# The first input's turn issued ahead of the later weights, their split behind the scores, and the input statistics after the score sums

## The chip, the cores and the metric

The kernel runs on one core of a Trainium2 chip. The core has five instruction streams that run side by side and meet only at semaphores: TensorE (PE, matmuls into PSUM banks), VectorE (DVE), ScalarE (ACT), GpSimd (POOL) and SyncE (SP), which here issues every DMA. The metric is the device time of one execution in microseconds. One execution was profiled; all times below that carry a position (at 25.79, say) are microseconds from the start of that execution's span.

## What is computed

The reference is a block of two graph layers over 128 graphs of 64 nodes with 384 features. All arithmetic is float32:

```python
h = max(layernorm(x), 0)
q, k, v = heads(h @ Wq + bq), heads(h @ Wk + bk), heads(h @ Wv + bv)      # 12 heads of 32
s = q @ k.T / sqrt(32) + beta * adj;  s = where(adj > 0, s, -9e15)
x = x + softmax(s) @ v                                                     # x1
h = max(layernorm(x), 0)
for wl, bl, ws, bs, wr, br, g, b in two_rounds:
    a = softmax(h @ h.T / sqrt(384)) * adj
    attn = a / (a.sum(-1) + 1e-10)
    ctx = upper(attn) @ (h @ wl.T + bl) + diag(attn) * (h @ ws.T + bs) + lower(attn) @ (h @ wr.T + br)
    h = max(layernorm(ctx, eps=1e-12) * g + b, 0)
x = x + h
```

## The kernel before

Four graphs (two tiles `t` of 128 rows, two graphs each) make a unit `u`; there are U = 32 units. Each float32 matmul is made of float16 halves, a "hi" and a "lo" part of both operands, in three matmuls. Each of the nine weight matrices (three 128x384 chunks each) is loaded as float32 into a landing buffer; ACT writes the hi half into `w_hi` (`split_weights`, line 604), and DVE the lo half into `w_lo` (line 933). The landing buffers are tiles that aren't in use yet: `p_nat`, `pT`, `qx` for weights 0 to 2 (q, k, v), and `c_E`, `c_F`, `x1_old`, `y`, `z1` for weights 3 to 5 (round E) and, once more, for 6 to 8 (round F). The second use of the same five tiles has to wait for the splits of the first.

The work is software-pipelined over three stages: pass `i` does the attention layer of unit `i` ("A"), the first graph round of unit `i-1` ("E") and the second round of unit `i-2` ("F"). Passes -2 to 3 are written out, passes 4 to 29 are a loop, and 30 to 34 are written out again. The order of the work on each engine is the order in which its function `body(i)` is written; nothing reorders it, and a wait at the head of a queue holds all that stands behind it.

What the rest speaks of, by lines of the profile:

- Input of unit u: SP loads `x_ln` (line 300 for unit 0, 341 for the others), DVE takes its statistics (`norm_stats("0")`, lines 944 and 948), POOL makes the inverse root and shift of them (`inverse_root`, lines 801 to 812), ACT normalizes and writes the hi half `h_nat` and the full value back into `x_ln` (`norm_split`, lines 623 and 626), POOL writes the lo half (918), and SP turns both halves with a DMA transpose into `hT_A` (348). The input of unit i+2 is prepared in pass i.
- Projections: PE line 412 (q and k, "QK"), 422 (v); ACT and DVE take the halves of q, k, v (699, 704, 1048, 1054). SP spreads q into `qx_both` (332), from which PE takes the scores (503).
- Softmax: DVE `score_sums` (1033, 1039), POOL `subtract_max` (843), ACT exp (689, 691), POOL `probabilities_lo` (851), SP turns `p_nat` into `pT` (382), PE `attend` (525), DVE divides (1131, 1133), POOL adds into `x_res` (904).
- Graph rounds: PE 450 (two sides stacked) and 422 (self) fill banks that DVE takes out at line 1014 into `d_full` or `c_E`/`c_F`; ACT 644 and POOL 836 split `d_full`. The similarity (PE 437) goes through DVE 964, ACT 658, POOL 821 and 827 (`ea`), DVE 972 to 978, and ACT 670 (`attn`) to PE's transpose at line 469 (`flip_attention`), which stands right ahead of `attend` on PE.
- `bias_rows` is scaled once by POOL (859) when the six bias loads (313, 315) have landed.

The order on DVE in `body(i)` around the change is:

```python
                if live(i + 2):
                    norm_stats("0", i + 2, x_ln, "x_in")
                    if is_first(i + 2):
                        split_weights(range(6))
...
                if live(u0):
                    dve.wait_ge(sem["madd"], due("madd", u0))
                    score_sums(u0, 0)
                    score_sums(u0, 1)
                if is_first(u0):
                    split_weights(range(6, 9))
```

Of the kernel before, what the change touches and what calls it, by code (L numbers as in the profile page):

```python
# [24 lines left out]
ALU = mybir.AluOpType  # L25
# [5 lines left out]
P = 128  # L31
N = 64
# [79 lines left out]
def build(nc, x, adj, weights, cols, rows, biases, beta, out):  # L112
    U = x.shape[0] // UG
    ctx = ExitStack()
    with ctx:
# [82 lines left out]
        late = chunks_of(*(b[:, :, :].rearrange("p t d -> p (t d)") for b in (c_s["E"], c_s["F"], x1_old, y, z1)))  # L198
        w_landing = [early[n * C:(n + 1) * C] for n in range(3)] + 2 * [late[n * C:(n + 1) * C] for n in range(3)]

# [83 lines left out]
        def _(sp):  # L284
# [15 lines left out]
            sp.dma_start(x_ln[:, :, :], x_rows(0)).then_inc(sem["x_in"], 16)  # L300
            for n in range(6):
                load_weight(n)
# [5 lines left out]
                if n == 2:  # L308
                    sp.dma_start(x_res[:, :, :], x_rows(0)).then_inc(sem["xres_in"], 16)
                    load_adj0(0)  # L310
            for r in range(2):
                for half, at in ((slice(0, N), 0), (slice(N, P), 2)):
                    sp.dma_start(bias_rows[half, r, 0, :], biases[3 * r + at, :].partition_broadcast(N))\
                      .then_inc(bias_in, 16)
                sp.dma_start(bias_rows[:, r, 1, :], biases[3 * r + 1, :].partition_broadcast(P)).then_inc(bias_in, 16)

            def body(i):
# [5 lines left out]
                if live(i):  # L323
# [6 lines left out]
                    for j in range(HC):  # L330
# [3 lines left out]
                          .then_inc(sem["qx_moved"], 16)  # L334
                if is_first(i):
                    for n in range(6, 9):
                        sp.wait_ge(w_lo_done, C * (n - 2))
                        load_weight(n)
                if live(i + 2) and not is_first(i + 2):
                    sp.wait_ge(sem["hA_lo"], due("hA_lo", i + 1))  # L340
                    sp.dma_start(x_ln[:, :, :], x_rows(i + 2)).then_inc(sem["x_in"], 16)
                if live(i + 1):
                    if live(i):
                        sp.wait_ge(filled["V"], nth("V", i, 1))
                    sp.wait_ge(sem["hA_hi"], due("hA_hi", i + 1))
                    sp.wait_ge(sem["hA_lo"], due("hA_lo", i + 1))
                    sp.nop(nofuse=True)
                    sp.dma_start_transpose(hT["A"][:, :, :, :].rearrange("p c x (t n) -> p (c x t) n", t=T),
                                           h_nat[:, :, :, :, :].rearrange("p c x t d -> p (c x t d)"))\
                      .then_inc(sem["hA_turned"], 16)  # L350
                if live(i):
                    sp.wait_ge(sem["v_hi"], due("v_hi", i))
# [9 lines left out]
                if live(uO + 1):  # L362
                    if is_first(uO + 1):
                        sp.wait_ge(w_lo_done, 9 * C)
                    sp.wait_ge(sem["x1_saved"], due("x1_saved", uO + 1))
# [232 lines left out]
        def _(act):  # L598
# [6 lines left out]

            split_weights(range(2))

            def norm_apply(which, u, dst, src, name):
# [98 lines left out]
            def body(i):  # L707
# [60 lines left out]
        def _(pool):  # L768
# [86 lines left out]
            def body(i):  # L855
                u0, uE, uF, uO, v = i, i - 1, i - 2, i - 3, i - 1
                if is_first(uE):
                    pool.wait_ge(bias_in, 96)
                    nc.gpsimd.tensor_scalar(bias_rows[:, :, :, :], bias_rows[:, :, :, :], WS, None, ALU.mult)\
                        .then_inc(bias_scaled, 1)  # L860
                if is_first(i + 1):
                    pool.wait_ge(const_in, 48)
                    nc.gpsimd.tensor_scalar(param_cols[:, 0:2, :], param_cols[:, 0:2, :], WS, None, ALU.mult)\
                        .then_inc(cols_scaled, 1)
                    zero_fill()
                if live(u0):
                    if live(uO):
# [10 lines left out]
                if live(uF):  # L878
                    for c in range(C):
# [3 lines left out]
                                                hT["F"][:, c, 0, :], ALU.subtract).then_inc(sem["tF_lo"], 1)  # L883
                if live(i + 2):
                    inverse_root("0", i + 2)
                if live(uE):
                    weigh_lo("E", uE, 0)
                if live(u0):
                    subtract_max(u0, 0)
                    subtract_max(u0, 1)  # L890
                    probabilities_lo(u0, 0)
                    probabilities_lo(u0, 1)
# [34 lines left out]
        def _(dve):  # L927
# [149 lines left out]
            def body(i):  # L1077
# [12 lines left out]
                if live(i + 2):  # L1090
                    norm_stats("0", i + 2, x_ln, "x_in")
                    if is_first(i + 2):
                        split_weights(range(6))
                        dve.wait_ge(const_in, 48)
                        dve.wait_ge(cols_scaled, 1)
                if is_first(uE):
# [7 lines left out]
                if is_first(u0):  # L1104
                    split_weights(range(6, 9))
                if joint_live(v):
                    similarity_max(v)
                if live(uE):
                    weigh_full("DE", "E", 0, uE, 0, (2,))
                if live(uF):  # L1110
                    weigh_full("DF", "F", 1, uF, 0, range(3))
# [65 lines left out]
```

## Time and profile before

| what | value |
|---|---|
| time, three runs | 1276.51 us median, 1274.11 to 1276.84 |
| the profiled execution | 1276.22 us, span 1274.4 us |
| PE | busy 1181.5 us (93% of the span) |
| DVE, ACT, POOL | 956.1, 732.7, 967.8 us (75%, 57%, 76%) |
| chain that ended last, by engine | PE 88%, DVE 3%, DMA 2%, SP queue 2%, POOL 2% |
| first matmul | at 25.79 us |

A busy share is an average over stages with different limits, so the table alone says only that PE leads. The profile's page also has a line of forty slices: PE's first slices read 1, 2, 7 tenths, then 9 from the fourth slice to the thirty-seventh, and the last three 7, 7, 4. The granted clock of PE is one of two levels, 1.2 or 2.4 GHz, written as 0.50 or 1.00; a share between them is a mean over the stretch. A matmul of a given shape takes about twice as long at the lower level.

### The profile page before, as it was taken

What the parts mean: (1) busy time and instruction counts of PE and PEld (TensorE: products, weight loads), DVE (VectorE), ACT (ScalarE), POOL (GpSimd) and SP (SyncE); (2) the same over time, 40 slices, a digit from 0 to 9 for tenths busy, and PEclk for the clock granted to TensorE, in tenths of its full rate; (3) what the DMA queues carried; (4) which work ended last, traced back from release to release, by engine and by line L of the source; (5) the groups of instructions that cost most, each with busy time, mean ns of one, the idle gap of its engine ahead of it and who ended that gap; (6) DMA issues with size and microseconds to landing.
All of it is one profiled execution on the core that took longest, in us unless ns stands there. A gap on an engine that the chain in (4) does not pass through costs nothing.

```text
span 1274.4 us, 45805 instructions
## 1 busy us (share of the span) xinstructions
PE 1181.5 (93%) x17024; PEld 845.6 (66%) x17024; DVE 956.1 (75%) x2116; ACT 732.7 (57%) x1662; POOL 967.8 (76%) x1207
## 2 busy tenths in 40 slices
PE   1279999999999999999999999999999999999774
PEld 1257766777777676777777767777677777776543
DVE  4546877777788777778877877788787777877753
ACT  4344565666556556665565566655656666565432
POOL 3266788888887788888777888877778888777753
PEclk9689999999999999999999999999999999999987
DMA  7655654556554455555544555645445555544311
GB/s 212 146 109 118 119 114 116 132 132 141 129 134 108 107 130 132 132 141 125 132 109 111 131 132 128 145 120 124 109 116 128 131 141 137 127 102 96 93 30 40
DMA packets 343933, 154.94 MB, mean 122 GB/s; under 512 B 290640, under 2 KB 335568, under 8 KB 343888
## 3 DMA queue, kind: packets, MB, share of 16 engines
q1 hardware_dynamic: 343888, 154.33, 52.0%
q8 instruction: 30, 0.49, 0.2%
q14 instruction: 15, 0.12, 0.0%
HBM read 52.83 MB, written 25.17 MB: 61 GB/s over the span
## 4 chain that ended last, share of the span: by engine, by line
PE 88%; DVE 3%; DMA 2%; SPq 2%; POOL 2%; issue 1%; ACT 1%; POOLq 0%; DVEq 0%; ACTq 0%
PE bank L450 30%; PE bank L422 22%; PE bank L412 14%; PE bank L503 5%; PE bank L484 5%; PE bank L525 4%; PE bank L437 3%; PE bank L404 3%; PE bank L469 1%; SPq L298 1%; DMA x_ln<-x 1%; DMA pT<-p_nat 1%; DMA hT_A<-h_nat 1%; POOL p_nat L851 0%; POOL x_res L904 0%
## 5 line engine op out<-in xcount | busy, mean ns | idle before, releaser
L1014 DVE TENSOR_TENSOR d_full<-bank,bias_rows 128x384 f32<-128x384 f32 x256 | 139.4, 554 | 101.2 <-PE bank L450 100.6
L450 PE MATMUL bank<-w_hi,hT_E 128*64 128x384 f16 x1536 | 207.3, 331 | 8.4 <-DVE c_E L1014 5.9
L450 PE MATMUL bank<-w_hi,hT_F 128*64 128x384 f16 x1536 | 200.7, 330 | 0.0
L412 PE MATMUL bank<-hT_A,w_hi 128*128 128x256 f16 x1152 | 193.4, 275 | 0.0
L412 PE MATMUL bank<-hT_A,w_lo 128*128 128x256 f16 x576 | 158.9, 276 | 25.8 <-DMA hT_A<-h_nat 25.8
L836 POOL TENSOR_TENSOR d_half_E<-d_full,d_half_E 128x384 f16<-128x384 f32 x128 | 116.0, 917 | 47.5 <-ACT d_half_E L644 47.3
L644 ACT CAST d_half_E<-d_full 128x384 f16<-128x384 f32 x128 | 64.1, 512 | 136.6 <-DVE d_full L1014 136.6
L836 POOL TENSOR_TENSOR d_half_F<-d_full,d_half_F 128x384 f16<-128x384 f32 x128 | 117.9, 942 | 22.2 <-ACT d_half_F L644 22.2
L450 PE MATMUL bank<-w_lo,hT_E 128*64 128x384 f16 x768 | 131.1, 329 | 0.0
L450 PEld LDWEIGHTS bank<-w_hi,hT_E 128*64 128x64 f16 x1536 | 94.6, 111 | 52.9 <-issue 25.1
L450 PE MATMUL bank<-w_lo,hT_F 128*64 128x384 f16 x768 | 127.2, 328 | 0.5 <-issue 0.5
L450 PEld LDWEIGHTS bank<-w_hi,hT_F 128*64 128x64 f16 x1536 | 87.5, 110 | 54.9 <-issue 20.0
L412 PEld LDWEIGHTS bank<-hT_A,w_hi 128*128 128x128 f16 x1152 | 113.9, 99 | 13.7
L689 ACT ACTIVATE p_nat<-s 128x768 f16<-128x768 f32 x64 | 53.9, 843 | 111.2 <-POOL s L843 111.0
L851 POOL TENSOR_TENSOR p_nat<-s,p_nat 128x768 f16<-128x768 f32 x64 | 104.7, 1656 | 10.3 <-ACT s L691 10.0
L871 POOL TENSOR_TENSOR x_res<-x_res,param_rows 128x768 f32<-128x768 f32 x32 | 58.2, 1818 | 68.1 <-DVE y L1074 66.7
L422 PE MATMUL bank<-w_hi,hT_F 128*128 128x384 f16 x384 | 104.7, 328 | 0.0
L422 PE MATMUL bank<-w_hi,hT_E 128*128 128x384 f16 x384 | 104.7, 328 | 0.0
L422 PE MATMUL bank<-w_hi,hT_A 128*128 128x384 f16 x384 | 103.9, 326 | 0.0
L613 ACT ACTIVATE z<-x_res,shift,rstd 128x384 f32<-128x384 f32 x64 | 41.8, 700 | 102.1 <-POOL shift L812 102.1
L843 POOL TENSOR_TENSOR s<-s,s_max 128x768 f32<-128x768 f32 x64 | 94.5, 1478 | 5.7 <-DVE s_max L1039 3.0
L412 PEld LDWEIGHTS bank<-hT_A,w_lo 128*128 128x128 f16 x576 | 56.9, 99 | 41.6 <-issue 34.9
(129 smaller groups left out, 3220.6 us busy)
## 6 DMA issues: line engine op xcount, KB each, us to landing
v_dup<-v_both SPq DMA_DIRECT2D x128, 198.0 KB, 3.8
x_ln<-x SPq DMA_DIRECT2D x32, 384.0 KB, 3.6
x_res<-x SPq DMA_DIRECT2D x32, 384.0 KB, 3.1
qx_both<-q_both SPq DMA_DIRECT2D x128, 96.0 KB, 2.3
out<-x_res SPq DMA_DIRECT2D x32, 384.0 KB, 2.5
x_old<-out SPq DMA_DIRECT2D x32, 384.0 KB, 4.9
out<-y SPq DMA_DIRECT2D x32, 384.0 KB, 4.3
adj<-adj SPq DMA_DIRECT2D x64, 64.0 KB, 2.4
```

The source lines that it names most:

```text
L412: last = nc.tensor.matmul(out_ap, wh[:, w, c, m * P:(m + 1) * P], h_[:, c, hh, node0:node0 + nodes], start=(n == 0), stop=(n == 3 * C - 1))
L422: last = nc.tensor.matmul(out_ap, h_[:, c, hh, t * P:(t + 1) * P], wh[:, w, c, :], start=(n == 0), stop=(n == 3 * C - 1))
L450: last = nc.tensor.matmul(out[side * N:(side + 1) * N, 0:D], h_[:, c, hh, at], wh[:, wround(r, which), c, :], start=(n == 0), stop=(n == 3 ...
L484: last = nc.tensor.matmul(ps(g, t)[own, 0:D], aT[:, ah, slot + t, own], d_half[stage_][:, t, gr, dh, :], start=(n == 0), stop=(n == 2))
L503: last = nc.tensor.matmul(dst, qx[qh][:, c * UG + graph, slot:slot + 2, :].rearrange("p h q -> p (h q)"), k_half[kh][:, c, graph * N:(grap ...
L644: nc.scalar.copy(d_half[stage_][:, t, gr, 0, :], d_full[:, of, gr, :])\
L689: nc.scalar.activation(p_nat[:, t, :, 0:4:3, :], s[:, t, :, :].rearrange("p a (g k) -> p a g k", g=G), ACT.Exp).then_inc(sem["p_hi"], 1)
L836: nc.gpsimd.tensor_tensor(d_half[stage_][:, t, gr, 1, :], d_full[:, of, gr, :], d_half[stage_][:, t, gr, 0, :], ALU.subtract)\
L843: nc.gpsimd.tensor_tensor(rows_of, rows_of, s_max[:, t, :].unsqueeze(2).to_broadcast([P, PAIRS * G, N]), ALU.subtract).then_inc(sem["s_sub ...
L851: nc.gpsimd.tensor_tensor(p_nat[:, t, :, 1:3, :], s[:, t, :, :].rearrange("p a (g k) -> p a g k", g=G), p_nat[:, t, :, 0:4:3, :], ALU.subt ...
L871: nc.gpsimd.tensor_tensor(x_res[:, :, :], x_res[:, :, :], param_rows[:, 0:1, :].to_broadcast([P, T, D]), ALU.add)\
L1014: nc.vector.tensor_tensor(dst, ps(g, 3 * t + which)[:, 0:D], bias_rows[:, r, which // 2, :], ALU.add)\
```

## The change

- Before pass -2, SP loads only weights 0 to 2 with the constants, the first `x_res` and `adj`. Weights 3 to 8 and the six bias loads are issued in pass -1, right after the DMA transpose of the first input. Weights 6 to 8 no longer wait for a split: they have landing buffers of their own (`last`: `d_half_F`, `hT_F`, `d_half_E`).
- ACT normalizes the first input before it splits any weight. The second input's `norm_split` moves from pass -1 into pass 0, behind the halves of q, k and v. Weights 3 to 5 are split in pass 0 ahead of the exps, weights 6 to 8 after the third input's `norm_split`. In pass 1, ACT waits for all splits before it writes `d_half_E`.
- DVE takes the statistics of input i+2 after the score sums, `similarity_max` and the third part of round E's first tile, in every pass, where they stood before round E's first two parts. It splits weights 0 to 2 in pass -2, 3 to 5 behind the score sums of pass 0, and 6 to 8 behind the statistics of pass 0.
- POOL does the inverse root of input i+2 between `subtract_max` and `probabilities_lo`, in every pass, where it stood ahead of round E's lo halves and `subtract_max`. It scales the biases in pass 0 instead of pass 1.
- PE's order is the same.

```diff
+        last = chunks_of(d_half["F"]..., hT["F"]..., d_half["E"]...)
+        w_landing = [b[n * C:(n + 1) * C] for b in (early, late, last) for n in range(3)]
...
             sp.dma_start(x_ln[:, :, :], x_rows(0)).then_inc(sem["x_in"], 16)
-            for n in range(6):
+            for n in range(3):
                 load_weight(n)
...
-            for r in range(2):
-                ... (the six loads of bias_rows)
...
-                if is_first(i):
-                    for n in range(6, 9):
-                        sp.wait_ge(w_lo_done, C * (n - 2))
-                        load_weight(n)
...
+                if is_first(i + 1):
+                    for n in range(3, 9):
+                        load_weight(n)
+                    for r in range(2):
+                        ... (the six loads of bias_rows)
...
                     if is_first(uO + 1):
-                        sp.wait_ge(w_lo_done, 9 * C)
+                        sp.wait_ge(w_lo_done, 6 * C)
...
-            split_weights(range(2))            # ACT, ahead of its first pass
...
                 if is_first(u0):
-                    split_weights(range(6, 9))
+                    norm_split(1)
+                    split_weights(range(3, 6))
+                if is_first(uE):
+                    act.wait_ge(w_lo_done, 9 * C)
                 if live(uE):
                     weigh_hi("E", uE, 0)
...
-                if live(i + 2):
+                if live(i + 2) and not is_first(i + 1):
                     norm_split(i + 2)
                 if is_first(i + 2):
-                    split_weights(range(2, 6))
+                    split_weights(range(3))
                     act.wait_ge(cols_scaled, 1)
+                if is_first(u0):
+                    split_weights(range(6, 9))
```

On SP, passes -2 to 0. The names are the tile that a DMA writes and the tensor or tile it reads; `c_E` to `z` are the landing buffers of weights 3 to 5, `d_half_F`, `hT_F` and `d_half_E` those of 6 to 8. Before:

```order
L294 DMA adj<-adj 64x4x64 x2
L298 DMA c_E<-weights 128x384 x2
...
L298 DMA z<-weights 128x384
L313 DMA bias_rows<-biases 64x384 x2
...
L315 DMA bias_rows<-biases 128x384
L341 DMA x_ln<-x 128x2x384
L348 DMA_TRANSPOSE hT_A<-h_nat 128x12x128
L294 DMA adj<-adj 64x4x64 x2
L332 DMA qx_both<-q_both 32x24x64 x4
L298 DMA c_E<-weights 128x384 x2
...
L298 DMA z<-weights 128x384
L341 DMA x_ln<-x 128x2x384
L348 DMA_TRANSPOSE hT_A<-h_nat 128x12x128
```

and after:

```order
L297 DMA adj<-adj 64x4x64 x2
L334 DMA x_ln<-x 128x2x384
L341 DMA_TRANSPOSE hT_A<-h_nat 128x12x128
L301 DMA c_E<-weights 128x384 x2
...
L301 DMA d_half_E<-weights 128x384 x3
L349 DMA bias_rows<-biases 64x384 x2
...
L351 DMA bias_rows<-biases 128x384
L297 DMA adj<-adj 64x4x64 x2
L329 DMA qx_both<-q_both 32x24x64 x4
L334 DMA x_ln<-x 128x2x384
L341 DMA_TRANSPOSE hT_A<-h_nat 128x12x128
```

The first input's transpose stands ahead of nine weight chunks and six biases instead of behind them; all eighteen later chunks and the biases now stand between it and the spread of q.

On DVE, pass 0, from the lo half of v on (`s` are the scores, `w_lo` the splits). Before:

```order
L1054 TENSOR_TENSOR v_both<-bank,v_both 128x12x32 x2
L944 BN_STATS stats<-x_ln 128x6 x2
L948 BN_AGGR mv<-stats 128x2 x2
L1033 SCALAR_TENSOR_TENSOR s<-bank,madd 128x384 x2
L1039 TENSOR_REDUCE s_max<-s 128x12
L1033 SCALAR_TENSOR_TENSOR s<-bank,madd 128x384 x2
L1039 TENSOR_REDUCE s_max<-s 128x12
L933 SCALAR_TENSOR_TENSOR w_lo<-c_E,w_hi 128x384 x2
...
L1059 TENSOR_SCALAR madd<-adj 128x256
```

and after:

```order
L1059 TENSOR_TENSOR v_both<-bank,v_both 128x12x32 x2
L1038 SCALAR_TENSOR_TENSOR s<-bank,madd 128x384 x2
L1044 TENSOR_REDUCE s_max<-s 128x12
L1038 SCALAR_TENSOR_TENSOR s<-bank,madd 128x384 x2
L1044 TENSOR_REDUCE s_max<-s 128x12
L938 SCALAR_TENSOR_TENSOR w_lo<-c_E,w_hi 128x384 x2
...
L949 BN_STATS stats<-x_ln 128x6 x2
L953 BN_AGGR mv<-stats 128x2 x2
L938 SCALAR_TENSOR_TENSOR w_lo<-d_half_F,w_hi 128x384 x4
...
L1064 TENSOR_SCALAR madd<-adj 128x256
```

The statistics of the third input moved from ahead of the score sums to behind them and behind nine splits.

On POOL, pass 1 (`s` minus its maximum, then the four small operations of the inverse root, then the lo half of the probabilities). Before:

```order
L801 TENSOR_SCALAR ve<-mv 128x2
L804 TENSOR_SCALAR neg_mean<-mv 128x2
L807 TENSOR_TENSOR rstd<-ve,half_power 128x2
L812 TENSOR_TENSOR shift<-neg_mean,rstd 128x2
L836 TENSOR_TENSOR d_half_E<-d_full,d_half_E 128x384 x2
L843 TENSOR_TENSOR s<-s,s_max 128x768 x2
L851 TENSOR_TENSOR p_nat<-s,p_nat 128x6x128 x2
L821 TENSOR_TENSOR m_s<-adjs,u_s 128x128
```

and after:

```order
L840 TENSOR_TENSOR d_half_E<-d_full,d_half_E 128x384 x2
L847 TENSOR_TENSOR s<-s,s_max 128x768 x2
L805 TENSOR_SCALAR ve<-mv 128x2
L808 TENSOR_SCALAR neg_mean<-mv 128x2
L811 TENSOR_TENSOR rstd<-ve,half_power 128x2
L816 TENSOR_TENSOR shift<-neg_mean,rstd 128x2
L855 TENSOR_TENSOR p_nat<-s,p_nat 128x6x128 x2
L825 TENSOR_TENSOR m_s<-adjs,u_s 128x128
```

The four operations moved from ahead of the subtraction to between it and the lo half of the probabilities; it is so in every later pass too.

## Rows read from the trace of the kernel before

**Rows 1.** Timeline of PE, `attend` of pass 0: start, us, engine, line, operation, tiles, count.

```profile
61.77 2.75 PE L525 MATMUL bank<-v_dup,pT 128*64 128x33 f16 x96 [21.81 <-DMA pT<-p_nat]
```

**Rows 2.** PE's waits, 130 to 1200 us: waited for, us, times, longest.

```profile
PE bank L450 <- issue: 1.4, 5, 0.5
```

**Rows 3.** Timeline of SP, first passes.

```profile
12.40 0.91 SPq L298 DMA_DIRECT2D x_old<-weights  x2
...
18.92 3.14 SPq L348 DMA_TRANSPOSE hT_A<-h_nat  x1
...
33.20 2.79 SPq L332 DMA_DIRECT2D qx_both<-q_both  x4
```

**Rows 4.** Timeline of POOL, ACT and DVE, first input and weight 2.

```profile
6.78 0.20 POOL L812 TENSOR_TENSOR shift<-neg_mean,rstd 128x2 f32<-128x2 f32 x1
...
9.22 0.69 ACT L623 ACTIVATE h_nat<-x_ln,shift,rstd 128x384 f16<-128x384 f32 x1
...
11.78 0.91 POOL L918 TENSOR_TENSOR h_nat<-x_ln,h_nat 128x384 f16<-128x384 f32 x1 [0.28 <-ACT x_ln L626]
...
14.36 1.50 DVE L933 SCALAR_TENSOR_TENSOR w_lo<-qx_both,w_hi 128x384 f16<-128x384 f32 x3 [4.35 <-ACT w_hi L604]
```

**Rows 5.** DMA issues around 19 us, last column us to landing.

```profile
hT_A<-h_nat SPq DMA_TRANSPOSE x1, 6.7
```

**Rows 6.** Stretches: us, PE, PEld, DVE, ACT, POOL busy, PE's clock, DMA share, GB/s.

```profile
15.00:16.00 1.00, 0.00 (x0) 0.00 (x0) 0.86 (x2) 0.15 (x1) 0.08 (x1) 1.00 1.07 361
37.00:48.00 11.00, 2.27 (x72) 2.15 (x72) 1.46 (x3) 4.24 (x10) 0.00 (x0) 0.79 0.96 245
80.00:85.00 5.00, 3.26 (x80) 2.33 (x76) 2.61 (x8) 0.86 (x2) 1.10 (x3) 1.00 0.70 159
```

**Rows 7.** Timeline of PE, first score matmul.

```profile
37.69 0.20 PE L503 MATMUL bank<-k_hi,qx_both 128*128 128x64 f16 x1 [1.02 <-DMA qx_both<-q_both]
```

**Rows 8.** Timeline of DVE and POOL, pass 0 and the bias scaling.

```profile
31.10 1.81 POOL L871 TENSOR_TENSOR x_res<-x_res,param_rows 128x768 f32<-128x768 f32 x1
...
47.10 1.02 DVE L944 BATCH_NORM_STATS2 stats<-x_ln 128x6 f32<-128x384 f32 x2 [9.32 <-DMA x_ln<-x]
...
51.34 0.95 DVE L1039 TENSOR_REDUCE s_max<-s 128x12 f32<-128x768 f32 x1
52.21 2.29 DVE L933 SCALAR_TENSOR_TENSOR w_lo<-c_E,w_hi 128x384 f16<-128x384 f32 x2
...
54.05 3.87 POOL L851 TENSOR_TENSOR p_nat<-s,p_nat 128x768 f16<-128x768 f32 x2
...
70.96 4.11 POOL L859 TENSOR_SCALAR bias_rows<-bias_rows 128x1536 f32<-128x1536 f32 x1
```

**Rows 9.** Timeline of DVE and POOL, pass 1.

```profile
82.29 1.02 DVE L944 BATCH_NORM_STATS2 stats<-x_ln 128x6 f32<-128x384 f32 x2 [5.10 <-DMA x_ln<-x]
...
90.21 3.24 POOL L851 TENSOR_TENSOR p_nat<-s,p_nat 128x768 f16<-128x768 f32 x2 [0.27 <-ACT s L691]
```

**Rows 10.** Timeline of a pass of the loop, 595 to 611 us.

```profile
595.10 0.23 POOL L801 TENSOR_SCALAR ve<-mv 128x2 f32<-128x2 f32 x1
...
596.53 1.79 POOL L836 TENSOR_TENSOR d_half_E<-d_full,d_half_E 128x384 f16<-128x384 f32 x2
...
599.34 0.33 PE L422 MATMUL bank<-w_hi,hT_E 128*128 128x384 f16 x1
...
600.05 0.55 DVE L1014 TENSOR_TENSOR c_E<-bank,bias_rows 128x384 f32<-128x384 f32 x1
...
601.68 3.25 POOL L851 TENSOR_TENSOR p_nat<-s,p_nat 128x768 f16<-128x768 f32 x2 [0.33 <-ACT s L691]
...
605.70 1.82 POOL L827 TENSOR_TENSOR ea<-m_s,sides 128x768 f32<-128x768 f32 x1
...
607.83 1.28 ACT L670 ACTIVATE attn<-ea,rden 128x128 f32<-128x128 f32 x4 [0.16 <-issue]
...
610.41 0.66 PE L469 MATMUL bank<-ident,attn 128*128 128x128 f32 x4
```

More of the change, by code:

```diff
@@ L198, in build @@
         late = chunks_of(*(b[:, :, :].rearrange("p t d -> p (t d)") for b in (c_s["E"], c_s["F"], x1_old, y, z1)))
-        w_landing = [early[n * C:(n + 1) * C] for n in range(3)] + 2 * [late[n * C:(n + 1) * C] for n in range(3)]
+        last = chunks_of(d_half["F"][:, :, :, :, :].rearrange("p t g x d -> p (t g x d)").bitcast(F32),
+                         hT["F"][:, :, :, :].rearrange("p c x n -> p (c x n)").bitcast(F32),
+                         d_half["E"][:, :, :, :, :].rearrange("p t g x d -> p (t g x d)").bitcast(F32))
+        w_landing = [b[n * C:(n + 1) * C] for b in (early, late, last) for n in range(3)]
         bank = [ctx.enter_context(nc.psum_tensor(f"bank{b}", [P, BANK], F32)) for b in range(8)]
@@ L310, in _ @@
                     load_adj0(0)
-            for r in range(2):
[L312 to L315, printed above, removed]
             def body(i):
@@ L350, in body @@
                       .then_inc(sem["hA_turned"], 16)
+                if is_first(i + 1):
+                    for n in range(3, 9):
+                        load_weight(n)
+                    for r in range(2):
+                        for half, at in ((slice(0, N), 0), (slice(N, P), 2)):
+                            sp.dma_start(bias_rows[half, r, 0, :], biases[3 * r + at, :].partition_broadcast(N))\
+                              .then_inc(bias_in, 16)
+                        sp.dma_start(bias_rows[:, r, 1, :], biases[3 * r + 1, :].partition_broadcast(P)).then_inc(bias_in, 16)
                 if live(i):
@@ L856, in body @@
                 u0, uE, uF, uO, v = i, i - 1, i - 2, i - 3, i - 1
[L857 to L860, printed above, removed]
                 if is_first(i + 1):
@@ L865, in body @@
                     zero_fill()
+                if is_first(u0):
+                    pool.wait_ge(bias_in, 96)
+                    nc.gpsimd.tensor_scalar(bias_rows[:, :, :, :], bias_rows[:, :, :, :], WS, None, ALU.mult)\
+                        .then_inc(bias_scaled, 1)
                 if live(u0):
@@ L883, in body @@
                                                 hT["F"][:, c, 0, :], ALU.subtract).then_inc(sem["tF_lo"], 1)
-                if live(i + 2):
-                    inverse_root("0", i + 2)
                 if live(uE):
@@ L890, in body @@
                     subtract_max(u0, 1)
+                if live(i + 2):
+                    inverse_root("0", i + 2)
+                if live(u0):
                     probabilities_lo(u0, 0)
@@ L1089, in body @@
                     value_lo(u0, 1)
[L1090 to L1095, printed above, removed]
                 if is_first(uE):
@@ L1104, in body @@
                 if is_first(u0):
-                    split_weights(range(6, 9))
+                    split_weights(range(3, 6))
                 if joint_live(v):
@@ L1109, in body @@
                     weigh_full("DE", "E", 0, uE, 0, (2,))
+                if live(i + 2):
+                    norm_stats("0", i + 2, x_ln, "x_in")
+                if is_first(i + 2):
+                    split_weights(range(3))
+                    dve.wait_ge(const_in, 48)
+                    dve.wait_ge(cols_scaled, 1)
+                if is_first(u0):
+                    split_weights(range(6, 9))
                 if live(uF):
```

## The prediction, made before the changed kernel was run

> **What bounds the kernel now.** I read PE's waits first, since PE is the busiest engine. Between 130 and 1200 us its largest wait is 1.4 us in all, over five places [rows 2]: the loop is bound by PE's own work, and no other engine can give anything there, only take. Before that it is another kernel: 25.79 us pass before the first matmul, and `attend` of pass 0 begins at 61.77 after PE has waited 21.81 us in one piece for `pT` [rows 1]. So the timelines of the first two passes are what counts, and I followed the chain that ends in `attend` of pass 1, after which PE is never idle for long. In pass 0 it goes: transpose of the first input, QK, q spread, scores, `score_sums`, subtraction, exp, lo half of the probabilities (I call its end p_lo), `pT`. Two links are remarkable. The transpose is issued at 18.92 and lands 6.7 us later [rows 3, 5], although its data were ready at 12.69 (11.78 + 0.91) [rows 4]: SP was issuing weights. And `score_sums` stand behind the statistics of the third input, for which DVE waits 9.32 us, to 47.10, while the scores began at 37.69 [rows 7, 8].
>
> **The start, part by part.** *First input.* The shift is ready at 6.98, but ACT normalizes only at 9.22 because it splits two weights first [rows 4]. Now it starts at about 7.05, 2.17 earlier, and the lo half ends at 12.69 - 2.17 = 10.5. SP issues `x_ln` and right behind it, at 11.1, the transpose that stood at 18.92. Landing took 6.7 us with 23 transfers just ahead of it [rows 5]; there are fewer now, but the queue is still full. Half of that is its own issue (3.14 us, [rows 3]), which bounds it from below; I take 6.2, so PE starts at 17.4. The other gate, the split of weight 2, ends at 14.36 + 1.50 = 15.9 [rows 4] and doesn't bind. Gain so far 8.4 us, of which much is given back.
>
> *The q spread.* PE needs 10.9 us from its first matmul to the end of v (25.79 to 37.69 less the 1.02 us wait, [rows 7]): v ends at 28.3. SP, free of the transpose at 11.1 + 3.1 = 14.3, issues eighteen chunks at 0.47 each (0.91 for two; with the gap between) and six biases and an `adj` pair, which I price at 0.6 each, between a chunk and one q transfer (2.79 / 4 = 0.70): 14.3 + 8.5 + 4.8 = 27.6. The four q transfers are issued to 30.4 [rows 3] instead of 35.99. The DMA engines are behind by then: 3.5 MB of weights at 361 GB/s [rows 6] are 9.8 us from about 17.4 on, 0.8 MB of biases 2.2 to 3.3, `adj` 0.5, so the queue is clear near 30.5 to 31, and q, whose small rows took some 3.5 us from first issue to landing behind an empty queue (33.20 to 37.69 with the issue), lands at 34.3. Bounds: 32.1 if it only follows its issue by the 1.7 us it took before (37.69 - 35.99); 38 if the queue drains at the 245 GB/s of 37 to 48 us [rows 6] (4.3 MB are 17.6 us). I take 34.3, by the 361 GB/s row, since that stretch carried nothing but the same weight chunks.
>
> *The scores run cold.* PE now idles 6 us ahead of them. Before, it idled from 40 on, and its granted clock from 37 to 48 us was 0.79 on average [rows 6], so it stood at the half level (1.2 GHz) for 4.6 of those 11 us, from 43.4 on, 3.4 us after PE stopped. The same idleness now lies between v and the scores, so these run at the lower level: 2.27 us for the 72 [rows 6] become between 2.3 and 4.5, I take 3.9. The last maximum then ends 1.7 us after the last score bank (a sum, 0.55, and the maximum, 0.95, with their gaps): 34.3 + 3.9 + 1.7 = 39.9. Before it was 52.29 [rows 8]. That is 12.4 us, the largest single step.
>
> *What is late next.* POOL. The second input's `norm_split` now comes after v's halves on ACT (from 28.8), so its lo half ends on POOL at 32.2. Behind it stand the bias scaling, 4.11 us [rows 8], moved here from pass 1 where nothing waited for it, and the bias add into `x_res`, 1.81: POOL reaches the subtraction at 38.2. This nearly matches the first maximum (38.0), so both subtractions end at 41.5. Then POOL must do the inverse root of the third input before it may start p_lo, and that needs DVE's statistics, which stand behind nine splits. A split takes 0.50 us alone [rows 4] and 1.15 beside a subtraction (2.29 for two, [rows 8]): from 39.9, 1.4 of them by 41.5, 7.6 x 0.50 = 3.8 more, so 45.3. Statistics 1.4 (two at 1.02 and the aggregates): 46.7. POOL's four operations 0.15 + 1.43 (595.10 to 596.53, [rows 10]): 48.3. p_lo, uncrowded since the next splits wait for ACT, 3.3: **51.6, against 57.92 before** [rows 8]. Gain **6.3 us**; half of what the scores gained is lost to the nine splits. The splits of weights 6 to 8 follow ACT to about 56 and the mask to 57, which is just ahead of the first division of `attend` (55.4 + 1.5 = 56.9): hidden, by nothing to spare.
>
> The Trainium skill ("SBUF — State Buffer", Who interferes with whom) says that a DVE instruction with two SBUF inputs and a GpSimd one that reads SBUF exclude each other entirely, whoever is later waiting for the other to finish. It speaks against putting nine such splits here: none would run until 41.5, and the start would gain 0.7 us less. The 1.15 us beside a subtraction against 0.50 alone agrees in direction [rows 4, 8].
>
> *Pass 1.* It is laid out like pass 0 before: DVE waits 5.10 us for `x_ln`, to 82.29, and p_lo begins at 90.21 [rows 9]. PE itself is done with the scores and with `c_E`'s bank at 83.3, after 3.26 us of the stretch from 80 to 85 [rows 6]. In before's time scale, without DVE's wait: the last score bank is 2.3 us ahead of that (the scores take 0.57 us a bank, the similarity and `c_E`'s matmuls follow), the last maximum 83.2, `c_E` 84.1, statistics 85.5, POOL's four operations 87.0, p_lo from 87.0 instead of 90.21: **3.2 us**. The 4.11 us bias scaling that leaves this pass was under the wait. `attend` of pass 1, and with it all that follows, is 6.3 + 3.2 = **9.5 us** earlier. The added wait on all splits ahead of `d_half_E` finds them done some 15 us before, and the tail has no input to prepare; both cost nothing.
>
> **The loop, where the change can only cost.** About 28 passes. DVE's wait for `x_ln` there hid work that PE did not need. What matters is that the inverse root now stands ahead of p_lo, on the chain p_lo, `m`, `ea`, `attn`, which feeds PE's transpose at 610.41. Worked out in one pass [rows 10]: `c_E`'s bank is full at 599.67 (599.34 + 0.33); `c_E` 599.70 to 600.26; statistics, overlapping by 0.09, to 601.55; POOL's four, 0.15 + 1.43, to 603.13; this is 1.45 later than 601.68. p_lo begins, `ea` begins 4.02 later as before (605.70 - 601.68) and ends at 608.97; ACT's four scalings from 609.05 to 610.33, and 0.14 to PE: 610.47. PE would have started at 610.41. **So a slack of 1.3 us (610.41 against 609.11) becomes a wait of 0.06 us.** `pT` lands 1.45 us later too; it was 2 us ahead of `attend`. Since PE is saturated, each such wait is paid in full: 28 x 0.07 = **2 us**. The chain is a sum of eight terms, and I don't trust it to better than 0.25 us: the cost lies between 0 and 28 x 0.3 = 8 us.
>
> **Sum.** 1276.22 of the profiled execution - 9.5 + 2.0 = 1268.7. The median of the runs stands 0.3 above that execution: **1269.0 us**.
>
> **Rivals.** (1) *The loop pays nothing:* the chain ends a tenth earlier than I add it up, 1276.5 - 9.5 = 1267, or 1265 if the start gains 2 more because q lands with its issue. For it: a sum of eight terms that comes out at 0.06 may as well be below zero, and the q transfers did land 1.7 us behind their issue. (2) *The start gains less:* q lands at 37 or later, behind SP and the full DMA queue, and the nine splits are slowed to 1.15 throughout. Then the maxima end at 43, p_lo at 55 to 56, and the start gains 5 to 6: 1272 to 1274. For it: eighteen chunks now stand ahead of q, and the stretch at 245 GB/s had q and chunks mixed as this one will. Against: even then the wait of 9.32 us is gone. (3) *Slower than before:* the loop's wait at line 469. It decides from 9.5 / 28 = 0.34 us a pass on; at 0.5 us, from POOL being slowed further by DVE's `d_full` additions that now run beside the four operations, it costs 14 us: 1281. Against: p_lo took 3.25 us beside the same additions before. (4) *It doesn't do what it says:* PE stays bound by something else at `attend` of pass 1, as by its v copies or the clock, and the start's gain stops at 3 us: 1274 to 1276.
>
> **How the numbers follow.** Forecast, 1267.5 to 1271.5: 0.45. Rival 1: 0.22. Rival 2: 0.15. Rival 3: 0.08, and a loop cost that only cancels the start 0.05. Rival 4: 0.05. The range has to leave out 0.2 at most: 1264.5 to 1275 leaves out rival 3, the cancelling cost and the ends of the others. A measurement tells 0.2% (2.55 us) from no change. Faster by more than that (under 1273.9) is the forecast, rival 1 and nearly all of rival 2: 0.81. Within it, the cancelling cost, rival 4 and the end of rival 2: 0.11. Slower, rival 3: 0.08.
>
> **What would show it.** In the changed profile: first matmul at 16 to 18; SP's q spread at 27 to 30; a half-clock stretch under the first scores; last maximum of pass 0 near 40; p_lo ending near 51.6 with POOL idle for some 5 us ahead of its four operations; `attend` of pass 0 near 55.4 and of pass 1 near 88; in the loop, a small PE wait for `attn`, absent before, with a pass 0 to 0.3 us longer. Wrong would be: a first matmul after 20, q later than 37, a PE wait at line 469 above 0.3 us a pass, or a wait of PE for `pT` in the loop.

## The result, and the profile after

| | before | after |
|---|---|---|
| median of 15 runs each | 1275.12 us (1273.28 to 1276.94) | 1279.01 us (1276.86 to 1279.5) |
| the profiled execution | 1276.22 us, span 1274.4 | 1277.25 us, span 1275.4 |
| `attend` of pass 0 / pass 1 begins | 61.77 / 97.74 | 55.44 / 88.42 |
| a pass of the loop | 36.605 us | 36.93 us |

By the ratio of the runs, the changed kernel takes 1.0025 of the time before (95%: 1.0017 to 1.0033): it is **slower by 0.25%**, or 3.2 us; the medians are 3.9 us apart. The forecast was 1269.0 us, with a range to 1275, so it was wrong in sign. The start came out as forecast; the loop gave all of it back.

PE's waits in the changed kernel from 130 to 1200 us (engine, line, what it waited for: us in all, times, longest), which answer to [rows 2]:

```profile
PE bank L470 <- ACT attn L669: 5.6, 26, 0.2
PE bank L451 <- DVE hT_E L960: 0.8, 2, 0.4
PE bank L451 <- issue: 0.5, 1, 0.5
```

The largest wait before was 1.4 us of "issue" in five places. Now a wait for ACT's `attn` stands at PE's transpose of the attention, about once a pass: small, regular, and absent before. The page's share of the chain that ended last says the same:

```profile
POOL 34%; issue 22%; PE 15%; ACT 14%; DVE 10%; SPq 2%; DMA 1%; POOLq 1%; ACTq 0%; DVEq 0%
```

It was PE 88% before. PE is as busy as it was (93%), but the chain runs through POOL. A busy share doesn't show such a turn; the chain and the waits do.

The start, timeline of the changed kernel (start, us, engine, line, operation, tiles; in brackets the idle time before), which answers to [rows 1, 3, 7 to 9]:

```profile
6.85 1.28 ACT L622 ACT_TABLE_LOAD   x1 [6.85 <-POOL rstd L811]
8.15 0.71 ACT L622 ACTIVATE h_nat<-x_ln,shift,rstd 128x384 f16<-128x384 f32 x1
...
12.19 2.96 SPq L341 DMA_TRANSPOSE hT_A<-h_nat  x1
...
28.89 2.95 SPq L329 DMA_DIRECT2D qx_both<-q_both  x4
...
33.56 0.24 PE L504 MATMUL bank<-k_hi,qx_both 128*128 128x64 f16 x1 [5.18 <-DMA qx_both<-q_both]
...
38.21 0.95 DVE L1044 TENSOR_REDUCE s_max<-s 128x12 f32<-128x768 f32 x1
38.32 3.22 POOL L847 TENSOR_TENSOR s<-s,s_max 128x768 f32<-128x768 f32 x2
39.08 2.87 DVE L938 SCALAR_TENSOR_TENSOR w_lo<-c_E,w_hi 128x384 f16<-128x384 f32 x2
...
46.67 0.22 POOL L805 TENSOR_SCALAR ve<-mv 128x2 f32<-128x2 f32 x1 [5.14 <-DVE mv L953]
...
48.11 3.24 POOL L855 TENSOR_TENSOR p_nat<-s,p_nat 128x768 f16<-128x768 f32 x2
...
55.44 2.75 PE L526 MATMUL bank<-v_dup,pT 128*64 128x33 f16 x96 [17.85 <-DMA pT<-p_nat]
...
80.96 3.23 POOL L855 TENSOR_TENSOR p_nat<-s,p_nat 128x768 f16<-128x768 f32 x2
```

Two things matter here: POOL stands idle for 5.14 us ahead of its four small operations in pass 0, and `p_nat` of pass 1 begins at 80.96 instead of 90.21. The same places in a pass of the loop, by which [rows 10] can be read again:

```profile
631.76 0.56 DVE L1019 TENSOR_TENSOR c_E<-bank,bias_rows 128x384 f32<-128x384 f32 x1
...
632.24 1.01 DVE L949 BATCH_NORM_STATS2 stats<-x_ln 128x6 f32<-128x384 f32 x2
...
633.76 0.22 POOL L805 TENSOR_SCALAR ve<-mv 128x2 f32<-128x2 f32 x1 [0.86 <-DVE mv L953]
...
635.19 3.25 POOL L855 TENSOR_TENSOR p_nat<-s,p_nat 128x768 f16<-128x768 f32 x2
...
639.16 0.42 DVE L977 TENSOR_REDUCE easum<-m_s 128x4 f32<-128x256 f32 x1 [0.54 <-POOL m_s L825]
639.21 1.81 POOL L831 TENSOR_TENSOR ea<-m_s,sides 128x768 f32<-128x768 f32 x1
...
639.69 1.35 DVE L980 SCALAR_TENSOR_TENSOR den<-esum,easum 128x4 f32<-128x4 f32 x1
...
641.07 0.18 DVE L983 RECIPROCAL rden<-den 128x4 f32<-128x4 f32 x1
...
641.33 1.28 ACT L669 ACTIVATE attn<-ea,rden 128x128 f32<-128x128 f32 x4 [2.11 <-POOL ea L831]
...
642.21 0.33 PE L451 MATMUL bank<-w_hi,hT_E 128*64 128x384 f16 x2
642.75 0.63 PE L470 MATMUL bank<-ident,attn 128*128 128x128 f32 x4 [0.21 <-ACT attn L669]
```

`ea` ends at 641.02. `attn` needs `rden` too, whose input `den`, an operation on four columns, takes 1.35 us and ends at 641.04: with `ea`, not before it. Between `ea` and `attn` stand 0.31 us, and the releaser that the view names, `ea`, hides that it was `rden`. Before, the same operations ended at the same distance from `ea`, which ended at 607.52, and `attn` began at 607.83:

```profile
607.00 0.54 DVE L975 SCALAR_TENSOR_TENSOR den<-esum,easum 128x4 f32<-128x4 f32 x1
607.57 0.18 DVE L978 RECIPROCAL rden<-den 128x4 f32<-128x4 f32 x1
...
610.15 0.33 PE L450 MATMUL bank<-w_hi,hT_E 128*64 128x384 f16 x2
```

There it cost nothing, because `attn` was early for PE. The last matmuls ahead of the attention's transpose start 0.26 us before it in before (610.15 to 610.41) and 0.54 in after (642.21 to 642.75): PE starts this transpose 0.28 us late. The view lists 0.21 of that as waiting.

**Where the time is**, between the two profiled executions: `attend` of pass 1 is 9.32 us earlier; from there to the first transpose of the attention in the loop 0.51 are lost (36.71 to 37.22), over 28 passes 8.99 (1024.94 to 1033.93), behind them 0.82. That adds up to the +1.0 of the spans. The profiled execution of after is 1.8 us below its own median and that of before 1.1 above its own, so the medians are 3.9 apart.

Where a pass of the loop grew can be read from the starts of PE's groups of matmuls (means over the 27 or 28 passes between 130 and 1190 us). Everything but two places takes 34.13 to 34.16 us in all four kernels; experiments 4 and 5 are told below:

| us per pass, start to start | before | after | experiment 4 | experiment 5 |
|---|---|---|---|---|
| from the first transpose of `c_E` to the first matmul on `hT_E` | 0.87 | 0.94 | 0.98 | 0.75 |
| from the start of the group on `hT_E` (450) right ahead of the attention's transpose to that transpose (469) | 1.58 | 1.85 | 1.59 | 1.58 |
| a pass | 36.61 | 36.92 | 36.69 | 36.47 |

So 0.26 us of the growth are the wait for `attn`. Another 0.07 are at PE's first matmul on `hT_E`, where the waits that are listed name DVE's lo half of `hT_E`; the remainder of the pass is 0.02 shorter. The 36.93 of the first table takes in one longer pass at its start.

### The profile page after: what moved, and what is told of

It is laid out like the page before. It is cut to its first block, busy times and chain, and to the rows that moved or that the text cites. A ratio compares the mean times of both kernels' runs of the same rounds, so it can differ in the third digit from the quotient of the medians.

```text
span 1275.4 us, 45806 instructions
## 1 busy us (share of the span) xinstructions
PE 1183.0 (93%) x17024; PEld 850.0 (67%) x17024; DVE 970.2 (76%) x2116; ACT 730.2 (57%) x1662; POOL 970.0 (76%) x1207
## 4 chain that ended last, share of the span: by engine, by line
POOL 34%; issue 22%; PE 15%; ACT 14%; DVE 10%; SPq 2%; DMA 1%; POOLq 1%; ACTq 0%; DVEq 0%
POOL d_half_F L840 7%; POOL s L847 6%; PE bank L451 5%; POOL d_half_E L840 5%; POOL p_nat L855 4%; POOL x_res L909 4%; PE bank L423 4%; POOL h_nat L923 3%; DVE c_F L1028 3%; DVE stats_F L949 2%; ACT u_s L657 2%; PE bank L413 2%; ACT c_E L612 2%; ACT hT_E L632 2%; POOL hT_F L886 2%
## 5 line engine op out<-in xcount | busy, mean ns | idle before, releaser
L643 ACT CAST d_half_E<-d_full 128x384 f16<-128x384 f32 x128 | 67.3, 526 | 117.1 <-DVE d_full L1019 116.9
L669 ACT ACTIVATE attn<-ea,rden 128x128 f32<-128x128 f32 x128 | 41.0, 390 | 75.0 <-POOL ea L831 59.3
```

The lines of the kernel that those rows point to most:

```text
L643: nc.scalar.copy(d_half[stage_][:, t, gr, 0, :], d_full[:, of, gr, :])\
```

## The experiments

Each was timed in five rounds beside before (1275.4 to 1275.9 us in these batches). "Old places" means: the statistics ahead of round E's first parts on DVE, the inverse root ahead of round E's lo halves on POOL. `starting(i)` is true for written-out passes below a number.

**1. Start alone.** After, with both in their old places from pass 2 on.

```diff
+        def starting(i): return isinstance(i, int) and i < 2
+                if live(i + 2) and not starting(i):      # POOL, old place; DVE alike
+                    inverse_root("0", i + 2)
-                if live(i + 2):
+                if live(i + 2) and starting(i):          # late place
```

> The changed kernel, with the input statistics and the inverse root in their old places from pass 2 on; passes -2 to 1 as changed. Theory (the start gains what was worked out, the loop gives all of it back): attend of pass 1 at 88.4, 9.3 us ahead of before, pass length back from 36.93 to 36.6 us, no PE wait for attn: 1275.1 - 9.3 = 1266 us, 1265 to 1268. Rival (the longer pass comes from something else in the change, such as how the passes stand to the DMAs after the new start): pass length stays at 36.9, 1277 to 1279.

1267.89 us, 0.9937 of before (0.9924 to 0.9949), 8.0 us under it; a pass takes 36.55 us, and no wait for `attn` is listed. As expected: with the loop left alone the start's gain is kept.

**2. Loop alone.** Before, with both in the late places from pass 2 on.

```diff
-                if live(i + 2):
+                if live(i + 2) and starting(i):          # old place
+                if live(i + 2) and not starting(i):      # late place, DVE and POOL
```

> The kernel before, with only the statistics and the inverse root moved as in the change from pass 2 on. Theory: pass length 36.9, PE waits about 0.2 us for attn in each of some 26 passes, 9 to 12 us slower than before: 1284 to 1287. Rival (the loop is unaffected, the start's gain is lost later by other means): 1275 to 1276.

1285.57 us, 1.0083 (1.007 to 1.0096); a pass takes 36.93 us. PE's waits from 130 us on begin with the row of the changed kernel:

```profile
PE bank L472 <- ACT attn L673: 6.1, 28, 0.2
```

So the late places cost some 10 us by themselves, and the changed loads have no part in it.

**3. Only POOL's root late**, statistics early, before otherwise.

```diff
-                if live(i + 2):
+                if live(i + 2) and starting(i):          # POOL only
                     inverse_root("0", i + 2)
```

> The kernel before, with POOL's inverse root moved between subtraction and lo half of the probabilities from pass 2 on, while DVE takes the statistics where it did before. This takes POOL's wait for DVE's statistics (0.86 us idle ahead of the root in the changed loop) off the chain and leaves only the root's own 1.43 us. Theory (the chain is a sum, and its slack decides): attn ends 0.3 to 0.4 us earlier than in the changed kernel, so PE waits 0 to 0.1 us a pass, 0 to 3 us slower than before: 1275 to 1278. Rival (any root ahead of the lo half costs the full 0.33 us a pass): 1284.

1280.4 us, 1.0042 (1.0026 to 1.0058); a pass takes 36.80 us, with seven listed waits for `attn`, 1.9 us. The direction was right, the size was not: even without waiting for the statistics, four small operations ahead of `p_nat` cost half of what both moves cost. By my slack of 1.3 us they should have cost next to nothing. That told me that the slack itself was put too large. A pass loses 0.16 us at the attention's transpose and 0.09 at the first matmul on `hT_E`.

**4. `den` with one input.** After, with `den` (a sum of two SBUF tiles) left out, so that `rden` is the reciprocal of `easum`; the term 1e-10 is missing from the result.

```diff
-                nc.vector.scalar_tensor_tensor(den, esum, 1e-10, easum, ALU.mult, ALU.add)
-                nc.vector.reciprocal(rden, den)
+                nc.vector.reciprocal(rden, easum)
```

> The changed kernel, with the denominator's addition left out: the reciprocal is taken of the sum itself (the term 1e-10 times esum is left out of the result), so DVE has no operation with two SBUF inputs between the sum and the reciprocal. Theory (that operation, 1.35 us here and done only when POOL's ea is done, holds rden and with it attn, which starts 0.31 us after ea instead of the 0.08 us that the prediction took): attn starts 0.1 us after ea, PE's wait of 0.21 us a pass vanishes or shrinks to below 0.05, 5 to 6 us faster than the changed kernel: 1273 to 1274. Rival (attn is held by ea itself or by ACT, or PE pays more for being stopped at all than the wait shown): 1278 to 1279, attn still 0.3 us after ea.

1270.45 us, 0.9963 (0.995 to 0.9976), 8.6 below after by the medians (6.8 by the profiled executions), where I had expected 5 to 6. The timeline of a pass:

```profile
636.41 0.42 DVE L977 TENSOR_REDUCE easum<-m_s 128x4 f32<-128x256 f32 x1 [0.54 <-POOL m_s L825]
636.46 1.81 POOL L831 TENSOR_TENSOR ea<-m_s,sides 128x768 f32<-128x768 f32 x1
636.94 0.18 DVE L980 RECIPROCAL rden<-easum 128x4 f32<-128x4 f32 x1
...
638.30 1.28 ACT L669 ACTIVATE attn<-ea,rden 128x128 f32<-128x128 f32 x4 [1.83 <-POOL ea L831]
```

`rden` is done while `ea` runs, `attn` begins 0.03 us after `ea`'s end instead of 0.31, and PE lists no wait for it. A pass takes 36.69 us. The chain is what PE waited for, and `den` was the part that I had missed. The table above shows the gain at this one place: 1.85 us are back to 1.59, and PE starts the transpose 0.14 us behind the end of `attn`, with nothing to spare. At `hT_E`, 0.04 us more are lost than in after.

**5. The same edit on before**, as its control.

> The kernel before with the same edit as e4_den_one_input (the term 1e-10 times esum is left out). A control: attn ends 1.3 us ahead of PE's need there. Theory: its operation is 0.2 us earlier and nothing else happens, 1275 to 1276, pass length 36.6. Rival (e4 gained because DVE does less work, not because of the chain): 5 us or more faster, 1270.

1272.99 us, 0.9975 (0.9966 to 0.9984): 2.9 us faster, which I had not expected. A pass goes from 36.605 to 36.466 us, although before waited nowhere for `attn`. The 0.14 us are gained at another place: 0.12 of them at the first matmul on `hT_E` (0.87 to 0.75), where experiment 4 gained nothing. So the rival does not explain experiment 4. But the control shows what `den` does not explain: with it left out of both kernels, a pass of the changed one is still 0.23 us longer (36.69 against 36.47), all of it at `hT_E`. That second wait was partly covered by the one for `attn`. Why DVE's half of `hT_E` comes later there, no run shows.

**6. Third input's statistics ahead of the splits** of weights 3 to 5 in pass 0, on top of 1.

```diff
+                if is_first(u0):
+                    norm_stats("0", 2, x_ln, "x_in")
                 if is_first(u0):
                     split_weights(range(3, 6))
```

> e1_start_only, with the third input's statistics ahead of the splits of weights 3 to 5 in pass 0. Theory (in pass 0 POOL idles 5.1 us for these statistics, and DVE's splits come next as the limit): p_lo ends near 47 instead of 51.35 and pT lands near 51, but DVE is busy with splits and the mask to 54, so the first division of attend, at 56.94 in the changed kernel, comes 2 to 3 us earlier only: 1265 against e1's 1268. Rival (the splits, held by POOL's operations, eat the whole gain): 1267 to 1268.

1264.89 us, 0.9916 (0.9902 to 0.993); `attend` of pass 0 at 52.72 against 55.92 in experiment 1. The nine splits that I found "late next" cost 3 us, as I had expected.

**7. Old places from pass 0 on**, with the change's loads, splits and turn order. Experiment 1 with `i < 0` instead of `i < 2`.

> The changed kernel's loads and splits, with statistics and inverse root in their old places in passes 0 and 1 as well. It tells apart what the issue order gives and what the place behind the scores gives. Theory: pass 0 hardly loses by it (statistics at 37 to 38.5 hold the scores by 3 us, but the root no longer waits behind the nine splits), pass 1 loses the 3.2 us: 2 to 3 us slower than e1, 1270 to 1271. Rival (the place behind the scores gave most of the start): 1274 or more.

1265.71 us, 0.9926 (0.9912 to 0.9939), 2.2 below experiment 1 by the medians, with intervals that overlap, where I had expected it 2 to 3 above. DVE waits 6.88 us for `x_ln`, but only to 37.26, some 5 us after the scores began (32.38), and the nine splits then stand behind the root, not ahead of it. `attend` of pass 0 is at 51.87, of pass 1 at 87.66. So the moved statistics win nothing even at the start: **the gain of 10 us is that of the rest of the change**, the deferred loads with the first input's earlier turn, the deferred splits and the later `norm_split` of the second input. No run takes these apart. The run also shows how DVE and POOL meet:

```profile
44.20 3.87 POOL L858 TENSOR_TENSOR p_nat<-s,p_nat 128x768 f16<-128x768 f32 x2
...
44.58 3.90 DVE L943 SCALAR_TENSOR_TENSOR w_lo<-c_F,w_hi 128x384 f16<-128x384 f32 x2
48.41 1.01 DVE L943 SCALAR_TENSOR_TENSOR w_lo<-x_old,w_hi 128x384 f16<-128x384 f32 x2
```

Two splits take 3.90 us beside `p_nat` and 1.01 behind it, and `p_nat` 3.87 instead of 3.24.

**8. q ahead of weights 6 to 8**, bias scaling back in pass 1, on top of 6.

```diff
-                    for n in range(3, 9):
+                    for n in range(3, 6):
                         load_weight(n)
...
+                if is_first(i):                          # behind the q spread of pass 0
+                    for n in range(6, 9):
+                        load_weight(n)
```

> e5_stats_ahead_of_splits, with the loads of weights 6 to 8 behind the q spread and POOL's bias scaling back in pass 1. Theory (q landed behind the queue of weights and POOL reached the subtraction late): first score matmul near 30 at the full clock instead of 33.56, p_lo ends near 43, attend of pass 0 near 47, first division near 48.6: 6 to 8 us faster than e1, 1260 to 1262. Rival (the bias scaling or the later landing of weights 6 to 8 gives it back in pass 1): 1265 to 1268.

1262.34 us, 0.9902 (0.9888 to 0.9915), the fastest of all, 13.5 us under before. The scores begin at 29.58, at full clock, and p_lo ends at 43.56, both as expected, yet `attend` of pass 0 begins only at 50.76 instead of near 47. SP's timeline shows where the time went:

```profile
34.77 2.03 SPq L304 DMA_DIRECT2D d_half_F<-weights  x4
...
42.05 6.59 SPq L389 DMA_TRANSPOSE pT<-p_nat  x2
```

The same two transposes took 3.28 us to issue in the changed kernel (49.81). What q gained, `pT` paid, most likely behind the weights: the DMA engines were busy throughout (share 1.08 from 42.0 to 45.5), but no run took those loads away.

**9. and 10. An early table load**, on top of 7 and of 8: a small activation at the head of ACT's queue, with a tile of 8 bytes a partition for its output.

```diff
+        warm = sb("warm", [P, T])                        # behind half_power
+            act.wait_ge(pool_const, 1)
+            nc.scalar.activation(warm[:, :], half_power[:, :], ACT.Identity, scale=1.0)
```

> The version with the change's loads and turn order and with the statistics and the root in their old places everywhere (1265.71 us), plus one small activation of a 128x2 constant at the head of ACT's queue, so that the table load of 1.28 us no longer stands behind the wait for the first input's shift. Theory (the table load is a term missed at the start): the load is done by 3 us, ACT normalizes at 7.05 to 7.1 instead of 8.15, the transpose is issued at 11.1 and PE's first matmul is at 16.6 instead of 17.68; everything behind it is 1.1 earlier: 1264.6 us. Rival (another gate takes its place, the split of weight 2 that ends on DVE near 16.2, or the DMA queue): the first matmul moves by less than 0.4 us and the time stays at 1265.3 to 1265.7.

> The fastest version so far (loads of weights 6 to 8 behind the q spread, bias scaling back in pass 1, third input's statistics ahead of the splits, old places in the loop: 1262.34 us), plus the same early table load. Theory: the first matmul moves from 17.74 to 16.7. What follows depends on SP's queue: attend of pass 0 (50.76) waits there for a transpose of the probabilities that SP took 6.59 us to issue behind the weights. If the queue starts 1.1 earlier as a whole, attend is at 49.7 and the time is 1261.2; if the queue's drain, set by the bytes and not by the start, holds it, attend stays at 50.5 to 50.8 and the time at 1262 to 1262.3.

1269.48 us, 0.9945 (0.9932 to 0.9959), and 1265.37, 0.9915 (0.9901 to 0.9929): 3.8 and 3.0 above the versions without it, a loss that neither expectation had. ACT normalizes at 7.12 and SP issues the transpose at 11.16, 1.03 earlier than in after, but it lands no sooner: the issue takes 4.02 us instead of 2.96, and PE starts at 18.33 (18.01 in after, 17.68 in 7). Two more runs took the edit apart.

**11. The tile alone**, unused, on top of 7, and **12. the activation with its tile allocated last**.

> The version with the statistics and root in their old places everywhere (1265.71 us), with nothing added but an unused tile of 8 bytes a partition behind half_power, so that the tiles allocated after it start 8 bytes later. The version with the early table load had this tile too and lost 3.8 us (1269.48), with a loop pass of 36.70 instead of 36.58 us, where a table load cannot act. Theory A (the shifted addresses cost): this kernel has the loop pass of 36.70, the mask's TENSOR_SCALAR of DVE at some 470 ns instead of 307, ACT's hT_F at 605 ns instead of 588, and 1269 us. Theory B (the activation or the earlier start costs): pass 36.58 and 1265.7 us.

> The early table load again, with its 8-byte tile allocated last, so that no other tile moves. Theory A (the shifted addresses cost): the loop pass is 36.58 again; the first matmul then tells what the early load itself is worth: 16.7 and 1264.7 us if the transpose follows its issue, or still 17.6 to 18.3 and 1265.7 us if the DMA queue ahead of the transpose sets its landing (in the run with the shifted tiles it was issued at 11.16 instead of 12.19 and landed at 18.3). Theory B: 1269 us and a pass of 36.70 as before.

1270.44 us, 0.9963 (0.995 to 0.9977), and 1266.49, 0.9917 (0.9904 to 0.9931). The early table load is worth nothing; the 8 bytes by which the later tiles moved cost some 4 us. By what, stays open: the profiled execution of 11 was its fastest (1267.69 us), with a pass of 36.59 us against 36.56 in 7 (means as in the table above). In 9, whose pass takes 36.69, 0.12 of the 0.13 us more are at the first matmul on `hT_E` (0.95 against 0.84), the second thin place of the loop. `den` takes 812 ns on average in 11 against 611 in 7. DVE's `TENSOR_SCALAR` of the mask, which I had suspected, does not tell them apart: its median is 282 ns against 280, and its means (413 and 306) are made by a few long ones, as in before (356).

## Why the prediction was wrong

*The start came out as forecast, in part by luck.* In the order of the working: q spread issued at 28.89 (27.6), scores at 33.56 (34.3) and at the lower clock (0.50), ending at 37.58, 4.0 us (3.9); last maximum 39.16 (39.9); subtractions to 41.54 (41.5); splits 45.2 (45.3); root 48.16 (48.3); `p_nat` 51.35 (51.6); `attend` 55.44 (55.4), and in pass 1 88.42 (88.2). The gain is 9.3 us against 9.5. The luck is in terms that were off and cancelled:

- q was issued 1.3 us later than worked out, but it landed 1.72 us behind the end of its issue (31.84 to 33.56), as before (1.70) and in experiment 7 (1.72), and not 3.9 behind it. The DMA queue that I had put in its way did not hold it; my lower bound, that q only follows its issue, was the mechanism. The 3.5 us that I gave q from its first issue to landing are 4.5 in the very rows cited (33.20 to 37.69).
- PE starts at 18.01, not 17.4, and the table load, which stood at 0.80 before and now runs behind the wait for the shift at 6.85, was overlooked; experiments 9 and 12 show that it didn't matter, since the transpose landed no sooner when it was issued earlier.
- The splits took 1.43 us beside a subtraction (2.87 for two), not 1.15, but DVE had begun them 0.8 earlier. By the Trainium skill ("SBUF — State Buffer", Who interferes with whom), the pair of ports that DVE and GpSimd share is an exclusive lock. The trace agrees: one split (1.12 us) ended near 40.2, between the two subtractions, and the other (1.82 us) at 41.95, 0.4 behind the second subtraction's end. What I drew from the page, that no split would get through before 41.5, was too strong: the pair changes hands between instructions.

*The loop was wrong, and the step that failed is the price of its chain:* "ACT's four scalings from 609.05". `ea` ends at 608.97 there, so I let `attn` follow by 0.08 us. Measured, it follows by 0.31, and [rows 10] already said so: `ea` ends at 607.52 (605.70 + 1.82) and `attn` starts at 607.83. I took that gap for ACT's own issue; it is `den` and `rden`. All other terms of this chain held: `c_E`, the statistics to 633.60, POOL's four, 4.02 us to `ea`, 0.14 to PE. With 0.23 more the wait is 0.29 us instead of 0.06, or 8 us in 28 passes instead of 2, and PE starts its transpose 0.28 us late in the pass shown, 0.26 on average. The slack "of 1.3 us" left out the same 0.14 to PE; it was 1.16.

The 8 us were my upper end for the loop, and they make the upper end of the range, 1275. Past that went 1 us more in the loop, 1.3 in the stretches ahead of it and behind it, whose cause stays open, and the 1.8 by which the median of after stands above its profiled execution. The sum also had no term for a second wait: 0.07 us a pass at the first matmul on `hT_E`, and 0.23 once `den` is out of both kernels. DVE's mask operation, which takes 1176 ns on average in after against 1018, is not its source: in experiment 4 it takes 1000 ns, and the time lost at `hT_E` is still there.

*The rivals.* Rival 3 named this wait, this line and the point from which it decides (0.34 us a pass), and the loop came to 0.33. I gave it 0.08 because I looked for its cause in slower operations beside `p_nat`; those did not slow (3.25 us). The cause was a term of my own sum. The sign that I had called wrong, a wait at line 469 above 0.3 us a pass, did not quite come (0.21 listed, 0.28 by the starts); the passes, 0.32 us longer, with the stretches around the loop were enough to eat the start's gain. Rival 2 and rival 4 are refuted by the start. Rival 1 had one thing right: q landed with its issue. Of "what would show it", the signs of the start came, the first matmul just at the edge (18.01), and so did a small wait for `attn`; the pass grew by slightly more than the "0 to 0.3 us" that I had allowed.

*What I should have weighed:* a chain of eight terms that leaves 0.06 us, repeated 28 times on a saturated PE, makes every 0.1 us of it worth 2.8 us. The start could only give once.

## What to carry to other kernels

Before you delay an operation in a loop whose busiest engine never waits, count the slack of the chain behind it to the last 0.1 us and multiply by the passes; take each gap between two operations from its row, and ask which input ended last, since the view names only one releaser. If the delay is to help the start, make it in the start's passes alone, and try the start without it: experiments 1 and 7 keep 8 and 10 us, 7 with no delay at all. When one thin wait is taken away, look for the next: here `hT_E` stood behind `attn`. When bulk loads are deferred, look which later small transfer now stands behind them (q here, then `pT`).

## What the runs showed of the hardware

- A DVE operation on four columns with both inputs in SBUF took as long as the POOL operation beside it had left: `den` 632 ns on average in before, 1325 in after, where it begins 0.48 us after `ea`, and it ends 0.02 us after `ea`. The reciprocal, with one input, takes 178 ns in both. The means from 130 to 1190 us (busy us, mean ns), before:

```profile
L975 DVE SCALAR_TENSOR_TENSOR den<-esum,easum 128x4 f32<-128x4 f32 x29 | 18.3, 632 | 3.0
```

and after:

```profile
L980 DVE SCALAR_TENSOR_TENSOR den<-esum,easum 128x4 f32<-128x4 f32 x28 | 37.1, 1325 | 2.9
L983 DVE RECIPROCAL rden<-den 128x4 f32<-128x4 f32 x28 | 5.0, 178 | 1.0
```

  By the Trainium skill ("SBUF — State Buffer", Who interferes with whom), a DVE instruction with two SBUF inputs and a GpSimd one that reads SBUF contend; this agrees, and an operation on four columns (1.35 us beside `ea`) was held as one on 384 was (1.99 us beside `p_nat` in experiment 7, 0.50 alone).
- SP's issue of a DMA transpose lasted longer behind bulk loads: 1.51 us for one in after at 32.89, 2.96 behind the weights of the start, and for two 6.59 in experiment 8 behind weights against 3.28 in after. A transpose issued 1.03 us earlier landed no earlier.
- Moving the tiles by 8 bytes a partition cost some 4 us in 1266 (experiments 11 and 12, 1270.44 against 1266.49), as much as the change itself; the cause is open. Variants that add a tile should allocate it last.
